# A two-layer graph network: the layer-1 pre-activation without its identity matmuls, and one-hots in another order

## The diff under test

The relative destinations are stored transposed within a group (tile by tile), so that the comparison which makes ST reads and writes contiguously. TensorE's identity matmul for p goes, and with it its wait for the gathers. VectorE waits for them instead, adds p to the PSUM half by half (4 tiles, 512 columns) into a new SBUF tile `pre`, and takes the dot products from `pre`. The path for unsorted edges is not touched.

```diff
+        pre = sb("pre", [P, 2, 4, D])
+        added = sem("added")
-                nc.vector.tensor_scalar(rel_nat[:, :], dst_f[:, :], base[:, 0:1], None, ALU.subtract).then_inc(dve_pro, 1)
+                nc.vector.tensor_scalar(rel_nat[:, :].rearrange("g (j p) -> g p j", p=P),
+                                        dst_f[:, :].rearrange("g (p j) -> g p j", j=TILES),
+                                        base[:, 0:1], None, ALU.subtract).then_inc(dve_pro, 1)
...
-                    nc.vector.tensor_scalar(ST[:, u, :, :].rearrange("w j p -> w p j"),
-                                            rel_bc[:, u, :].rearrange("w (p j) -> w p j", j=TILES),
+                    nc.vector.tensor_scalar(ST[:, u, :, :].rearrange("w j p -> w (j p)"), rel_bc[:, u, :],
                                             iota_p[:, 0:1], None, ALU.is_equal).then_inc(st_ready, 1)
...
-                        dve_logits(dve, before[1], SLOTS * before[0] + before[1], 2 * (before[1] % 2))
+                        added_logits(*before)
...
+                def added_logits(i, u):
+                    g = SLOTS * i + u
+                    dve.wait_ge(gath1[u], TILES * DMA * (i + 1))
+                    for half in range(2):
+                        dve.wait_ge(h_done, 2 * g + 1 + half)
+                        if there(g - 1):
+                            dve.wait_ge(dot_done, g)
+                        p_part = ring[:, u, half * GE:(half + 1) * GE].rearrange("p (j c) -> p j c", c=2 * D)[:, :, D:2 * D]
+                        nc.vector.tensor_tensor(pre[:, half, :, :], p_part,
+                                                ps4[2 * (u % 2) + half][:, :].rearrange("p (j c) -> p j c", c=D),
+                                                ALU.add).then_inc(added, 1)
+                    for half in range(2):
+                        dve.wait_ge(added, 2 * g + 1 + half)
+                        for j in range(4):
+                            last = nc.vector.scalar_tensor_tensor(act_out[:, 4 * half + j, :], pre[:, half, j, :], 0.0, w2_bc,
+                                                                  ALU.max, ALU.mult,
+                                                                  accum_out=logit[:, u, 4 * half + j:4 * half + j + 1])
+                    last.then_inc(dot_done, 1)
...
                     g = SLOTS * i + u
-                    pe.wait_ge(gath1[u], TILES * DMA * (i + 1))
                     pe.wait_ge(q_in[u], DMA * (i + 1))
                     pe.wait_ge(st_ready, g + 1)
                     if there(g - 2):
                         pe.wait_ge(dot_done, g - 1)
-                    for j in range(TILES):
-                        cols = ps4[2 * (u % 2) + j // 4][:, (j % 4) * D:(j % 4 + 1) * D]
-                        nc.tensor.matmul(cols, ident[:, :], ring[:, u, (2 * j + 1) * D:(2 * j + 2) * D], start=True, stop=False)
-                        for k in range(3):
-                            last = nc.tensor.matmul(cols, ST[:, u, j, :], q_win[:, u, k * D:(k + 1) * D],
-                                                    start=False, stop=k == 2)
-                        if j % 4 == 3:
-                            last.then_inc(h_done, 1)
+                    for half in range(2):
+                        bank_of = ps4[2 * (u % 2) + half]
+                        for j in range(4):
+                            for k in range(3):
+                                last = nc.tensor.matmul(bank_of[:, j * D:(j + 1) * D], ST[:, u, 4 * half + j, :],
+                                                        q_win[:, u, k * D:(k + 1) * D], start=k == 0,
+                                                        stop=k == 2)
+                        last.then_inc(h_done, 1)
```

More of the change, by code:

```diff
@@ L871, in dve_layer1 @@
                 dve_second1(dve, PAIRS - 2)
-                dve_logits(dve, SLOTS - 1, G - 1, 2)
+                added_logits(TURNS - 1, SLOTS - 1)
                 sums(TURNS - 1, SLOTS - 2)
```

## The computation

```python
def layer1(x, src, tgt, W1, b1, W2, b2, gamma, beta):
    edge_feat = jnp.concatenate([x[src], x[tgt]], axis=1)
    h = jax.nn.relu(edge_feat @ W1 + b1)
    w = jax.nn.sigmoid(h @ W2 + b2)[:, 0]
    agg = jax.ops.segment_sum(w[:, None] * x[src], tgt, num_segments=x.shape[0])
    return layernorm(x + agg) * gamma + beta

x = layernorm(x + layer0(x, edge_attr, src, dst, ...))
out = layernorm(x + layer1(x, src, dst, ...))
```

## Where the time went without the edit

| | |
|---|---|
| median of 3 runs | 2362.16 us (2352.63 to 2362.80) |
| profiled execution, its span | 2362.9 us |
| PE busy, PEld busy | 1595.6 us (68%), 1417.3 us (60%) |
| DVE busy | 1550.6 us (66%) |
| POOL busy | 1780.2 us (75%) |
| chain that ended last | POOL 53%, issue 19%, PE 16%, DMA 8% |
| gathers of layer 1 (line 798), first and last start | 1094.8 and 2326.1 us |
| VectorE add with one PSUM operand, 128 columns (line 558) | 0.29 us |
| VectorE add with one PSUM operand, 256 columns (line 521) | 0.41 us |

### Profiler output for the unedited kernel

One profiled execution on the slowest core, in us unless ns is written; L12 is line 12 of the kernel. 1 busy time (PEld: TensorE's weight loads), 2 busy tenths in 40 slices (PEclk: granted clock), 3 DMA queues, 4 the chain that ended last, 5 costly groups with the idle time before them and its releaser, 6 DMA issues.

```text
span 2362.9 us, 38679 instructions
## 1 busy us (share of the span) xinstructions
PE 1595.6 (68%) x10412; PEld 1417.3 (60%) x10412; DVE 1550.6 (66%) x5926; ACT 119.4 (5%) x320; POOL 1780.2 (75%) x1672
## 2 busy tenths in 40 slices
PE   4777877776787778674666666666666666666664
PEld 3666666665566667563565656565655656665654
DVE  6566575666656665645577776777677767777776
ACT  2000000000000000000000000000000000000000
POOL 7777777777777777773777787778777777777773
PEclk9777698778877877876787777777777777777786
DMA  4334343434444333423444444444444444444441
GB/s 120 118 117 125 107 132 109 125 116 123 118 118 122 118 115 115 125 87 90 119 130 125 121 120 128 124 126 124 126 126 122 125 124 125 121 124 125 122 123 49
DMA packets 190044, 279.26 MB, mean 118 GB/s; under 512 B 78062, under 2 KB 123269, under 8 KB 190006
## 3 DMA queue, kind: packets, MB, share of 16 engines
q0 software_dynamic: 66560, 163.68, 24.4%
q1 hardware_dynamic: 103752, 100.66, 14.5%
q10 hardware_dynamic: 19693, 14.48, 2.3%
HBM read 263.98 MB, written 14.69 MB: 118 GB/s over the span
## 4 chain that ended last, share of the span: by engine, by line
POOL 53%; issue 19%; PE 16%; DMA 8%; DVE 1%; POOLq 0%; ACT 0%; DVEq 0%
POOL ring L204 27%; POOL ring L798 26%; PE ps L891 6%; DMA ring<-table,src_slot 5%; PE ps_agg L688 4%; PE ps L893 3%; DMA ring<-in_x_dram,src_slot 3%; PE ps_agg L904 1%; PE ps L467 0%; PE ps L469 0%; DVE S L856 0%; POOLq L314 0%; PE ps L468 0%; DMA q_parts<-q_blk 0%; DVE stats L322 0%
## 5 line engine op out<-in xcount | busy, mean ns | idle before, releaser
L798 POOL DMA_INDIRECT ring<-table,src_slot x832 | 979.0, 1177 | 286.8 <-issue 251.2
L204 POOL DMA_INDIRECT ring<-in_x_dram,src_slot x832 | 800.3, 962 | 259.3 <-issue 253.2
L891 PE MATMUL ps<-ring,ident 128*128 128x128 f32 x1664 | 524.7, 410 | 419.5 <-DMA ring<-table,src_slot 419.5
L688 PE MATMUL ps_agg<-S,ring 128*128 128x128 f32 x3328 | 526.6, 328 | 241.0 <-DMA ring<-in_x_dram,src_slot 234.3
L688 PEld LDWEIGHTS ps_agg<-S,ring 128*128 128x128 f32 x3328 | 495.5, 238 | 279.0 <-DMA ring<-in_x_dram,src_slot 253.4
L891 PEld LDWEIGHTS ps<-ring,ident 128*128 128x128 f32 x1664 | 378.6, 280 | 437.2 <-issue 394.0
L893 PE MATMUL ps<-q_win,ST 128*128 128x128 bf16 x2496 | 370.0, 274 | 0.0
L569 DVE SCALAR_TENSOR_TENSOR act_out<-ps,bcast 128x128 f32<-128x128 f32 x832 | 198.9, 298 | 229.1 <-PE ps L893 228.6
L893 PEld LDWEIGHTS ps<-q_win,ST 128*128 128x128 bf16 x2496 | 288.2, 130 | 35.3
L827 DVE TENSOR_SCALAR ST<-rel_bc,iota_p 128x1024 bf16<-128x1024 bf16 x104 | 260.6, 2509 | 0.1
L856 DVE TENSOR_SCALAR S<-iota_w,rel,weight 128x128 f32<-128x128 f32 x832 | 224.0, 357 | 5.6 <-ACT weight L575 3.8
(11 more groups left out here) (112 smaller groups left out, 1038.7 us busy)
## 6 DMA issues: line engine op xcount, KB each, us to landing
ring<-in_edge_attr_dram SPq DMA_DIRECT2D x103, 512.0 KB, 3.4
rel_bc<-rel_rows SPq DMA_DIRECT2D x104, 256.0 KB, 3.4
ring<-in_x_dram,src_slot POOLq DMA_INDIRECT x832
ring<-table,src_slot POOLq DMA_INDIRECT x832
q_win<-q_parts SPq DMA_DIRECT2D x104, 96.0 KB, 2.1
table<-tab_blk ACTq DMA_DIRECT2D x26, 242.0 KB
q_parts<-q_blk ACTq DMA_DIRECT2D x26, 181.5 KB
src_slot<-in_src_dram SPq DMA_DIRECT2D x206, 4.0 KB, 1.5
```

The lines of the kernel that those rows point to most:

```text
L204: nc.gpsimd.indirect_dma_start(out=ring[:, u, j * D:(j + 1) * D], out_offset=None, in_=x, in_offset=bass.IndirectOffsetOnAxis(ap=src_slot[ ...
L688: last = nc.tensor.matmul(ps_agg[u % 2][:, at:at + W], ring[:, u, lhs_at + j * D:lhs_at + (j + 1) * D], S[:, u, j, :], start=j == 0, stop= ...
L798: nc.gpsimd.indirect_dma_start(out=ring[:, u, 2 * j * D:2 * (j + 1) * D], out_offset=None, in_=table, in_offset=bass.IndirectOffsetOnAxis( ...
L891: nc.tensor.matmul(cols, ident[:, :], ring[:, u, (2 * j + 1) * D:(2 * j + 2) * D], start=True, stop=False)
```

## Forecast, written ahead of the run

The prediction took GpSimd's gathers to bound layer 1: from 2362 us it took 191 of gather excess, added 20 for remaining holds and 5 for dot products, and took off 3 at the tail, giving 2193 us, range 2165 to 2255.

## Measured

The edit saved 7.8% of the run time.

| | before | after |
|---|---|---|
| median | 2357.86 us (4 runs, 2352.63 to 2362.80) | 2174.48 us (4 runs, 2173.24 to 2175.32) |
| profiled execution, its span | 2362.9 us | 2171.4 us |
| PE, DVE, POOL busy | 1595.6, 1550.6, 1780.2 us | 1351.5, 1463.5, 1595.4 us |
| layer-1 gathers, first to last start | 1094.8 to 2326.1 us | 1092.6 to 2139.3 us |
| last gather's start to the end | 36.8 us | 32.1 us |

The ratio is 0.9216 (95% interval 0.9195 to 0.9236): 7.8% less time. The median of before has moved from the 2362.16 us shown at first because one more run joined it.

What follows compares the result with a forecast made beforehand.

Steps and rivals of the forecast that it cites:

- GpSimd sets the pace and TensorE waits: Layer 1: GpSimd issues 8 gathers a group, 104 groups making 1230 us; TensorE waits 419.5 us for gathered rows.
- the gathers' excess over an undisturbed one: Layer-1 gathers beside the line 827 comparison: 1177 against 947 ns, 1.84 us a group, 191 us on the path.
- about 20 us of holding: Layer-1 gathers still held by the contiguous comparison: 57 or 15 us by its length, taken as 20 us.
- 5 us from adds and dot products: Layer 1: 5 us charged for dot products reading two SBUF operands, though one beside a gather left it at 0.94 us.
- the sum: Whole kernel: 2362 - 191 + 20 + 5 - 3 = 2193 us.
- The comparison's length: Contiguous comparison making ST: 1.17 us at 0.98 ns a column, or 0.6 us if twice as fast.
- The rule for a short hold: Holds shorter than the 1.25 us gather pitch cost their square over twice the pitch: 0.55 or 0.14 us a group.
- The adds: Two VectorE adds from PSUM, 512 columns each, come to 0.66 us by the 0.98 ns slope.
- VectorE would stay about where it was, with room: VectorE loses over 1.3 us of comparison and gains the adds, so its load stays about the same, with room.
- the dot products, which now read two SBUF operands: Layer-1 dot products on VectorE: such an instruction beside a gather left it at 0.94 us; charged 5 us.
- The tail: The 1664 fp32 instructions leaving TensorE, 524.7 us busy, were in its waiting time: worth about 3 us there.
- The strongest way to slower: Comparison, adds and eight dot products hold GpSimd throughout: 3.6 us a group against 1.84, about 2545 us; slower 0.03.

## Review

### Why the prediction was right, and where it missed

The main cause: in layer 1 the kernel is paced by GpSimd, which issues 8 gathers a group, and the old strided bf16 comparison of 2.51 us, once a group, held one gather off until it ended. 102 gathers carried 187 us of such excess. The contiguous comparison takes 0.484 us and holds none over 1.19 us. With the contiguous comparison alone the kernel took 2183.26 us, with everything but it 2338.78 us, with the whole change 2174.48 us, against 2358 us before. With a contiguous comparison of 5120 columns, which nothing reads, added to each group of the whole change it took 2295.42 us (one run), all of the 121 us in the gathers: what holds them is how long such a comparison lasts, not strided writes alone.

- That GpSimd sets the pace and TensorE waits: right. With the identity matmuls kept and the comparison contiguous, 175 of the 183 us were there.
- That the gathers' excess over an undisturbed one, 1.84 us a group or 191 us, is what can be won: right. They lost 184.5 us of busy time, and their stretch shrank by 184.6 us.
- That about 20 us of holding would remain from the new comparison and 5 us from adds and dot products: too much. These are the terms of the sum that were mis-sized. All that is left over an undisturbed gather is (955 - 947) ns x 832 = 7 us. The comparison's length was put at 0.6 to 1.17 us from 0.98 ns a column for two fp32 adds (the rounded figures it names, 0.41 and 0.29 us, give 0.94; unrounded, 415 and 287 ns give 1.00). It is 0.484 us, and two contiguous lengths measured (0.486 us for 1024 columns, 1.565 us for 5120) put a column at 0.26 ns. With 7 in place of 25 us the sum is 2175 us, beside 2174.48 measured. That it is so close is partly luck: the sum starts at 2362 us, the median of three runs of a kernel whose runs spread from 2352.63 to 2362.80, and from the 2357.86 us of four runs it would be 2171 us.
- The rule for a short hold (its square over twice the 1.25 us pitch) came near where the length was known: for 0.484 us it gives 0.094 us a group, 10 us in all, against 7 us, which also holds what the adds and dot products cost. For the 1.14 us of the comparison with strided reads it gives 0.52 us a group, 54 us, against 66 us of gather time. Some of that is luck. The rule takes the comparisons as spread evenly over the pitch, and they are not: in the kernel after, 23 of 103 begin 0.25 to 0.37 us into a gather and cost it nothing, 21 begin at 1.0 to 1.12 us and cost the next gather 0.10 us each.
- The adds: 0.66 us each foretold, 0.684 us measured. That VectorE would stay about where it was, with room: near. Over 1300 to 2100 us it was busy 577 us before and 615 us after; at 11.85 and 10.08 us a group that is 8.6 and 7.7 us for each group.
- That the dot products, which now read two SBUF operands, leave the gathers nearly alone: right. Eight run in every group, and the whole excess is 7 us.
- The tail, where TensorE's saved work was to show: 3 us foretold, 4.7 us measured. The strongest way to slower, in which adds and dot products would hold GpSimd for their whole length, was not seen at all.
- Not foreseen: beside a strided comparison, the rest of the change is worth 19 us by itself. It moved the comparison to where it begins 0.75 us or later in a gather in 75 groups of 102, and there the same 2.5 us cost 1.4 to 1.6 us and not 2.0 to 2.2 us. The excess by starting point was alike in both kernels and reproduces the difference. In the whole change this gain has nothing left to act on.

The Trainium skill, "SBUF — State Buffer", section "Who interferes with whom", says that VectorE and GpSimd share a pair of SBUF ports, and that of a VectorE operation in a 2-port mode and a GpSimd one, whichever issues first takes the pair for its whole length while the other waits. The traces agree on the wait: the held gather of 3.08 us ended 0.11 us after the comparison did. They do not agree on who waits: that gather had begun 0.47 us before the comparison, and the comparison still ran its usual 2.50 us. By the Trainium skill, "VectorE: DVE Perf Modes", section "Mode 4×_2P — both tricks at once", a contiguous bf16 operation with one source handles 4 elements a cycle over both port pairs, an estimate of 0.26 ns a column at its 0.96 GHz. The two contiguous lengths give (1565 - 486) / 4096 = 0.26 ns, and the one of 5120 columns does hold gathers, as a 2-port mode would.

### What to carry to other kernels

When an engine that issues indirect gathers sets the pace, compare the mean of its instructions with their median: a mean of 1177 against 949 ns says that something holds single ones off, and the timeline names it. Then shorten the one instruction that overlaps the long ones, here by writing bf16 contiguously, before taking work from engines that only wait. A large saving of matmul time (524.7 us here) is worth little while TensorE waits for gathers: with the contiguous comparison in place, all the rest of the change brought 9 us, 5 of them in the tail.

### What the runs showed of the hardware

- The same 1024-column bf16 comparison took 0.484 us contiguous, 1.138 us with reads 16 bytes apart, and 2.51 us with writes 256 bytes apart. In the prologue the subtraction that stores the relative destinations (fp32 in, bf16 out, 104x1024) went the same way: 0.753 us contiguous, 2.509 us with such writes.
- Whether a gather is held depends on when the comparison begins. Beside a comparison with strided writes, gathers that were up to 0.59 us into their 0.95 us were held until 0.11 us after the comparison's end (all but one, at 0.50 us), and those from 0.63 us on passed; beside one with strided reads a gather was still held at 0.68 us. A gather that starts 0.2 us or more into a comparison with strided writes ends about 0.3 us after it (1551.69 against 1551.37 us in the kernel before); with strided reads, or with the contiguous one of 5120 columns, it ends 0.82 us after it (1533.75 against 1532.93 us with strided reads). Why these differ was not tried.
- TensorE's granted clock over 1300 to 2100 us fell from 0.79 to 0.71 once the identity matmuls were gone, between its two levels of 1.2 and 2.4 GHz, and was 0.84 with them and the quick comparison. The aggregation matmul took 402 instead of 280 ns on average (275 ns at the median before, 421 ns after), with 369 us of idle time before it. In one group, after 5.48 us without a matmul, the clock over 1503 to 1507 us was 0.50, the lower level, while these matmuls ran, and 1.00 from 1508 us, behind them. GpSimd's idle time did not change, so it cost nothing that the gathers show.
